# A fused embedding, attention and routed feed-forward kernel: the second feed-forward product and the item/geo product in 64-column tiles, the feed-forward result copied by ScalarE and turned back, and the steps of four engines in another order

## The chip, the core and the metric

The kernel runs on one core of one Trainium2 chip. The core has five engines that run side by side, each through its own list of instructions in order, and that wait for each other on semaphores: TensorE (PE) multiplies matrices and transposes, with weight loads on a track of their own (PEld); VectorE (DVE) and ScalarE (ACT) do elementwise work and read the accumulator memory PSUM; GpSimd (POOL) does elementwise work on SBUF and issues the gathers; SyncE (SP) issues the other transfers. The metric is the device time of one execution in microseconds (us). Lower is better.

## What is computed

128 sequences of 128 tokens each. A token's id picks a row of 152 numbers from a table (64 of an item embedding, 64 of a geo table, 24 of a visit table). Then, per token:

```python
item_h = gelu(item_emb @ w_item + b_item)          # exact gelu
geo_h = gelu(fourier_feat @ w_geo + b_geo)
visit_h = gelu(visit_feat @ w_visit + b_visit)
cat = concatenate([item_h, geo_h, visit_h])
fused = layer_norm(gelu(cat @ w_fuse + b_fuse)) * gamma + beta
h = item_emb + 0.1 * fused * (id != 0)
h = h + attention(layernorm(h))                    # 4 heads of 16 within a sequence, softmax, Wo
x3 = layernorm(h)
weights = x3 @ wr + br                             # one number per token
# in each sequence the 63 tokens with the largest weights are chosen; for them
y = (gelu(x3 @ w1 + b1) @ w2 + b2) * weights       # tanh gelu
out = h + x3 + (y for the chosen tokens, else 0)
```

All of it is float32; only the attention result is rounded to bfloat16 on its way to Wo.

## The kernel before

The 128 sequences are worked in 32 groups of four. Tokens lie on the 128 partitions, so a group is a tile of 128 x (4 x 64). The function `step(i, ...)` of each engine is one turn of a software pipeline, in which five groups are in work at once: group a = i+2 is embedded (gathered rows transposed to `ig_in` and `vi_in`, item and geo product, gelu to `cat`, fuse product, gelu to `fused`, transposed to `ft`, first layer norm, result `R`), group b = i+1 is normalized and gets q, k and v, group c = i gets its attention scores, group e = i-1 its attention result, and group d = i-2 its layer norm, routing weights and feed-forward. Each engine's order is written out by hand in its `step`. `pipeline` runs the first turns unrolled, the middle ones in a loop of two turns, and the last ones unrolled; "late" turns (i of 32 and 33) have no group c left. Every `wait(engine, name, ...)` is a semaphore wait that holds all that stands behind it on that engine.

Names that matter below. On PE: the scores S (line 863, waits for all four `exp` of the turn before), the item/geo product (871), the attention values (808), the fuse product of `catv` and `cat` (890 and 892; `w_fe` and `w_fo` are 128 columns wide, half of them zero), the transposed maxima (908), q (915), k (920), x3 transposed (927), the transposed attention result "ot" (760), `fused` transposed to `ft` (941), the first feed-forward product (951), v (958), the scores transposed (826), the second feed-forward product (784: `hid` is the weights, eight matmuls of 64 columns moved, written as two instructions each) and the Wo product (774). On DVE: statistics and moments (`st` 507, `mv` 514, `ve` 517), centring (`c`, 525), scaling (`x` or `s`, 529), the row maxima (`neg_max`, 612, four per turn), `k_s` (672), `o_t` (680), `rm` (704), the result of the embedding `R` (709, which lets POOL go on), `W` (716), `Y` (603), `idx` (619). On POOL: the reciprocal roots `rs` (313, one for each of three layer norms), four gathers (305), `gv` (331), `u` in two steps (319, 324: the part of R that needs no layer norm), `xw` = x3 times wr (371), and `R` + x3 (374).

Behind the last turn stands the routing. It has two parts: sequences 0 to 111, whose selection DVE makes in turns 30 and 31, and sequences 112 to 127, whose selection comes after the last turn. For each, `W` is transposed (794), seven rounds of an 8-wide maximum with replacement follow (557, 558), then `select` (lines 563 to 576), a transpose to `coef` (801 and 582), and the sums `add_routed` on DVE (593, 597) and POOL (353, 357): Y times coef, added to R, stored by SP. The second selection can start when `W` of the last group is there, and that needs `xw` of the last group from POOL. The functions that the change touches, and what calls them:

Of the kernel before, what the change touches and what calls it, by code (L numbers as in the profile page):

```python
# [32 lines left out]
ALU = mybir.AluOpType  # L33
# [3 lines left out]
P = 128  # L37
# [30 lines left out]
    ("w_ig", P), ("w_vi", 2 * P), ("w_fe", P), ("w_fo", P), ("w_fv", P), ("w_2", 2 * D),  # L68
    ("w_o", D), ("ident", P),
    ("gamma", D), ("beta", D), ("bv", D), ("b2", D), ("wr", D), ("br", 1),  # L70
    ("b_ig", 1), ("b_vi", 1), ("b_fu", 1), ("b_q", 1), ("b_k", 1), ("b_1", 2),
# [8 lines left out]
def build(nc, ids, table, packed, out):  # L80
    with ExitStack() as ctx:
# [3 lines left out]
        def sem(name):  # L85
# [58 lines left out]
        hid = sb("hid", [P, 2, GT])  # L144

# [33 lines left out]
            "hid_ready", "f2_ready", "y_ready",  # L179
# [117 lines left out]
        def _(pool):  # L297
# [62 lines left out]
            def step(i, odd, half):  # L360
# [5 lines left out]
                if on(a):  # L366
                    rstd(ve1, rs1, "ve1_ready", "rs1_ready", a)
                if on(d):
# [5 lines left out]
                    pool.tensor_tensor(of(R, d), of(R, d), x3[:, :, :], ALU.add  # L374
                                       ).then_inc(S["r_ready"], 1)
                if on(nxt):
                    visit(nxt, 1 - odd, half + 1 + odd)
                    base(nxt, 1 - odd)
                if on(a):
                    rstd(ve2, rs2, "ve2_ready", "rs2_ready", a)  # L380

                if type(i) is int and i >= NG - 1:
                    pool.wait_ge(coef_ready, 1)
                    wait(pool, "y_ready", 1, TAIL // GB - 1)
                    last = len(POOL_SUMS) - 1
                    for n in (range(2, last) if i > NG else (i - NG + 1,)):
                        add_routed(n)
# [8 lines left out]
        def _(act):  # L396
# [11 lines left out]

            def step(i, odd, half):
                a, b, c, e, d = i + 2, i + 1, i, i - 1, i - 2  # L410
                if on(a):
                    wait(act, "gt_ready", 1, a)
                    act.activation(ig_in[:, :], bank[4][:, :], ACT.Copy).then_inc(S["gt_out"], 1)
                    wait(act, "vt_ready", 1, a)
                    act.activation(vi_in[0:GB * VD, :], bank[5][0:GB * VD, 0:P], ACT.Copy
                                   ).then_inc(S["vt_out"], 1)
                    wait(act, "ig_ready", 1, a)
                    act.activation(cat[:, :], bank[6][:, :], ACT.Gelu, bias=w["b_ig"]  # L418
                                   ).then_inc(S["cat_ready"], 1)
                    wait(act, "vi_ready", 1, a)  # L420
# [11 lines left out]
                if on(b):  # L432
                    wait(act, "xt_ready", 1, b)
                    ends(act, "v_ready", 1, b - 1)
                    act.activation(x2t[:, :], bank[4][:, 0:2 * P], ACT.Copy).then_inc(S["x2t_ready"], 1)
                if on(c):
# [3 lines left out]
                                   ).then_inc(S["max_t_ready"], 1)  # L440
# [596 lines left out]
```

## Time and profile before

| | |
|---|---|
| median of 3 runs | 539.45 us (537.14 to 543.65) |
| the profiled execution: device time | 540.11 us |
| its span in the trace | 538.1 us |
| PE busy | 469.0 us (87%) |
| DVE busy | 436.6 us (81%) |
| ACT busy | 373.7 us (69%) |
| POOL busy | 344.6 us (64%) |
| chain of work that ended last, by engine | DVE 39%, PE 23%, issue 19%, POOL 9%, ACT 4% |

The busy share is a mean over stages. From about 72 to 462 us the kernel is in its even turns; behind them come the routing and the last groups, in which the granted TensorE clock falls to half (0.5 in the last tenth of the span, that is 1.2 of 2.4 GHz). "Issue" in the chain is time in which an engine waited for nothing that the profile shows.

### The profile page before, as it was taken

What the parts mean: (1) busy time and instruction counts of PE and PEld (TensorE: products, weight loads), DVE (VectorE), ACT (ScalarE), POOL (GpSimd) and SP (SyncE); (2) the same over time, 40 slices, a digit from 0 to 9 for tenths busy, and PEclk for the clock granted to TensorE, in tenths of its full rate; (3) what the DMA queues carried; (4) which work ended last, traced back from release to release, by engine and by line L of the source; (5) the groups of instructions that cost most, each with busy time, mean ns of one, the idle gap of its engine ahead of it and who ended that gap; (6) DMA issues with size and microseconds to landing.
All of it is one profiled execution on the core that took longest, in us unless ns stands there. A gap on an engine that the chain in (4) does not pass through costs nothing.

```text
span 538.1 us, 16134 instructions
## 1 busy us (share of the span) xinstructions
PE 469.0 (87%) x5636; PEld 364.6 (68%) x5636; DVE 436.6 (81%) x1657; ACT 373.7 (69%) x630; POOL 344.6 (64%) x410
## 2 busy tenths in 40 slices
PE   0677799999999999999999999999998999977753
PEld 0455677777777777777777777777776777755642
DVE  1256788889888988888888889888887889877787
ACT  0325677877778888888877777777787888744630
POOL 5466567666766776677776766677766777321664
PEclk9989999999999999999999999999999999986555
DMA  3111111111111111111111111111111111000344
GB/s 106 23 24 25 26 27 25 25 25 21 20 19 19 21 21 24 24 24 24 24 24 24 24 24 21 20 18 20 20 19 24 24 24 24 1 2 3 79 117 117
DMA packets 23716, 15.80 MB, mean 29 GB/s; under 512 B 18832, under 2 KB 21520, under 8 KB 23568
## 3 DMA queue, kind: packets, MB, share of 16 engines
q0 software_dynamic: 6144, 9.97, 12.6%
q1 hardware_dynamic: 17552, 5.58, 3.8%
q8 instruction: 11, 0.18, 0.1%
q14 instruction: 9, 0.07, 0.0%
HBM read 11.08 MB, written 4.19 MB: 28 GB/s over the span
## 4 chain that ended last, share of the span: by engine, by line
DVE 39%; PE 23%; issue 19%; POOL 9%; ACT 4%; DVEq 3%; DMA 2%; POOLq 0%; ACTq 0%; SPq 0%
DVE st L507 7%; DVE neg_max L612 6%; POOL rs L313 5%; DVE mv L514 5%; PE psum L915 4%; DVE s L529 4%; PE psum L920 3%; DVE rm L704 2%; ACT prob L464 2%; DVE R L709 2%; POOL G L305 2%; PE psum L927 2%; DVE x L529 2%; PE psum L863 2%; PE psum L871 1%
## 5 line engine op out<-in xcount | busy, mean ns | idle before, releaser
L313 POOL TENSOR_TENSOR rs<-ve,minus_half 128x4 f32<-128x4 f32 x96 | 101.0, 1052 | 104.6 <-DVE ve L517 104.0
L305 POOL DMA_INDIRECT G<-table,idx x128 | 125.2, 978 | 40.3 <-issue 36.6
L612 DVE TENSOR_REDUCE neg_max<-psum 128x4 f32<-128x512 f32 x128 | 84.3, 681 | 3.6 <-PE psum L863 3.6
L784 PE MATMUL psum<-wt,hid 128*128 128x64 f32 x512 | 68.8, 291 | 2.0 <-ACT hid L457 2.0
L784 PEld LDWEIGHTS psum<-wt,hid 128*128 128x128 f32 x512 | 64.5, 205 | 5.9 <-ACT hid L457 2.4
L464 ACT ACTIVATE prob<-psum 128x512 f32<-128x512 f32 x128 | 66.1, 602 | 1.9 <-PE psum L826 1.5
L863 PE MATMUL psum<-k_s,q_s 32*128 32x128 f32 x1024 | 39.4, 292 | 12.2 <-ACT prob L464 12.1
L863 PEld LDWEIGHTS psum<-k_s,q_s 32*128 32x128 f32 x1024 | 33.6, 194 | 19.6 <-issue 13.7
L672 DVE TENSOR_SCALAR k_s<-psum,wt 128x512 f32<-128x512 f32 x32 | 24.0, 751 | 26.4 <-PE psum L920 26.4
L464 ACT ACT_TABLE_LOAD x32 | 41.1, 1283 | 5.9 <-PE psum L826 5.4
L457 ACT ACT_TABLE_LOAD x31 | 39.8, 1283 | 7.6 <-PE psum L951 7.1
L457 ACT ACTIVATE hid<-psum,wt 128x512 f32<-128x512 f32 x64 | 40.5, 684 | 5.4 <-PE psum L951 5.0
L507 DVE BATCH_NORM_STATS2 st<-R 128x6 f32 (+1 forms) x256 | 39.3, 216 | 5.3 <-DVE R L709 3.2
L871 PE MATMUL psum<-ig_in,wt 128*128 128x512 f32 x64 | 37.1, 662 | 6.4 <-DVE R L624 3.5
L951 PE MATMUL psum<-x3t,wt 64*128 64x256 f32 x256 | 38.9, 426 | 1.1 <-ACT x3t L451 0.5
L826 PE MATMUL psum<-q_s,k_s 32*128 32x128 f32 x1024 | 38.1, 284 | 1.6 <-DMA q_s<-max_t 0.9
L418 ACT ACT_TABLE_LOAD x30 | 38.5, 1283 | 0.5
L430 ACT ACTIVATE fused<-psum,wt 128x256 f32<-128x256 f32 x32 | 15.2, 475 | 32.8 <-PE psum L892 32.8
L418 ACT ACTIVATE cat<-psum,wt 128x512 f32<-128x512 f32 x32 | 22.0, 687 | 22.5 <-PE psum L871 22.5
L808 PE MATMUL psum<-prob,V 128*32 128x128 f32 x1024 | 36.3, 285 | 0.0
L826 PEld LDWEIGHTS psum<-q_s,k_s 32*128 32x128 f32 x1024 | 31.8, 187 | 6.1 <-DMA q_s<-max_t 1.9
L514 DVE BATCH_NORM_AGGREGATE mv<-st 128x2 f32<-128x6 f32 x384 | 35.5, 154 | 0.2
(112 smaller groups left out, 1073.0 us busy)
## 6 DMA issues: line engine op xcount, KB each, us to landing
out<-R SPq DMA_DIRECT2D x11, 256.0 KB, 2.9
G<-table,idx POOLq DMA_INDIRECT x128
wt<-packed SPq DMA_DIRECT2D x1, 1028.0 KB, 5.0
out<-R SPq DMA_DIRECT2D x2, 512.0 KB, 4.1
q_s<-max_t SPq DMA_DIRECT2D x32, 8.0 KB
out<-R SPq DMA_DIRECT2D x2, 128.0 KB, 2.6
ids_sb<-ids SPq DMA_DIRECT2D x1, 64.0 KB, 1.9
```

Of the source, the lines that this page charges most:

```text
L305: pool.indirect_dma_start(G[par][:, b, :], None, table, bass.IndirectOffsetOnAxis(ap=idx[par][:, b:b + 1], axis=0),).then_inc(gathered[par ...
L313: pool.tensor_tensor(rs[:, :], ve[:, :], minus_half[:, :], ALU.pow).then_inc(S[dst], 1)
L418: act.activation(cat[:, :], bank[6][:, :], ACT.Gelu, bias=w["b_ig"]).then_inc(S["cat_ready"], 1)
L457: act.activation(by_row(hid[:, m, :]), two_banks((ffn_bank(d), ffn_bank(d) + 1), m), ACT.Gelu_apprx_tanh, bias=w["b_1"][:, m:m + 1]).then_ ...
L464: act.activation(prob[:, :, h, :], bank[h].rearrange("p (b q) -> p b q", b=GB), ACT.Exp, scale=SCALE).then_inc(S["prob_ready"], 1)
L507: last = dve.bn_stats(st[:, b, :], src(b))
L514: last = dve.bn_aggr(mv[:, b, :], st[:, b, :])
L612: dve.tensor_reduce(neg_max[:, GB * h:GB * h + GB], bank[h].rearrange("p (b k) -> p b k", b=GB), AX, ALU.max, negate=True).then_inc(S["max ...
L784: last = mm(bank[ffn_bank(d) + 1][:, s * D:(s + 1) * D], hid[:, m, slot(s)[0]], w["w_2"][:, m * D:(m + 1) * D], start=(m == 0), stop=(m == 1))
L826: last = mm(bank[h][:, tok], k_s[odd][rows, tok], q_s[odd][rows, tok], start=True, stop=True, tile_position=(ROW * h, 0))
L863: last = mm(bank[h][:, tok], q_s[odd][rows, tok], k_s[odd][rows, tok], start=True, stop=True, tile_position=(ROW * h, 0))
L871: mm(bank[6][:, :], w["w_ig"], ig_in[:, :], start=True, stop=True).then_inc(S["ig_ready"], 1)
```

## The change

- **Second feed-forward product.** `w_2` is now the weights (64 columns), `hid` is moved (256 columns), in two column tiles of 64 that write the two halves of the partitions; the result lies transposed. ScalarE copies it to `y_t` and adds `b_2` on the way (new `ffn_copy`), PE transposes it back (new `ffn_back`, two transposes), and DVE only copies it to `Y`.
- **Item/geo part of the fuse product.** One `w_f` of 64 columns in two column tiles in place of `w_fe` and `w_fo`.
- **A table load early.** An ACTIVATE on one element (`table_for`) brings the table of the tanh gelu ahead of `q_s`.
- **Order.** The steps of PE, DVE, ACT and POOL stand in another order, and `moments` is split into `means` and `variances`.

```diff
-    ("w_ig", P), ("w_vi", 2 * P), ("w_fe", P), ("w_fo", P), ("w_fv", P), ("w_2", 2 * D),
+    ("w_ig", P), ("w_vi", 2 * P), ("w_f", D), ("w_fv", P), ("w_2", 2 * D),
...
             def ffn_second(d):
                 wait(pe, "hid_ready", 2, d)
-                for s in range(GB):
-                    for m in range(2):
-                        last = mm(bank[ffn_bank(d) + 1][:, s * D:(s + 1) * D],
-                                  hid[:, m, slot(s)[0]], w["w_2"][:, m * D:(m + 1) * D],
-                                  start=(m == 0), stop=(m == 1))
+                for m in range(2):
+                    for r in range(2):
+                        last = mm(bank[ffn_bank(d) + 1][r * D:(r + 1) * D, 0:2 * P],
+                                  w["w_2"][:, m * D:(m + 1) * D],
+                                  hid[:, m, r * 2 * P:(r + 1) * 2 * P],
+                                  start=(m == 0), stop=(m == 1), tile_position=(0, r * D))
                 last.then_inc(S["f2_ready"], 1)
+            def ffn_back(d):
+                wait(pe, "yt_ready", 1, d)
+                for j in range(2):
+                    last = mm(bank[ffn_bank(d) + 1][:, j * P:(j + 1) * P],
+                              y_t[:, j * P:(j + 1) * P], ident, start=True, stop=True,
+                              is_transpose=True)
+                last.then_inc(S["yb_ready"], 1)
...
+            def ffn_copy(d):
+                wait(act, "f2_ready", 1, d)
+                ends(act, "yb_ready", 1, d - 1)
+                act.activation(y_t[:, :], bank[ffn_bank(d) + 1][:, 0:2 * P], ACT.Identity,
+                               bias=w["b_2"]).then_inc(S["yt_ready"], 1)
...
                     mm(bank[6][:, 0:2 * P], w["w_fv"], catv[:, :], start=True, stop=False)
-                    for n, wf in enumerate(("w_fe", "w_fo")):
-                        last = mm(bank[6][:, 0:2 * P], w[wf],
+                    for n in range(2):
+                        last = mm(bank[6][n * D:(n + 1) * D, 0:2 * P], w["w_f"],
                                   cat[:, :].rearrange("p (r s q) -> p s r q", r=2, s=2)[:, n],
-                                  start=False, stop=(n == 1))
+                                  start=False, stop=True, tile_position=(0, n * D))
...
                 if on(a):
                     rstd(ve1, rs1, "ve1_ready", "rs1_ready", a)
-                if on(d):
-                    wait(pool, "x3_ready", 1, d, alone=True)
-                    wait(pool, "w_ready", 1, d - 1, alone=True)
-                    pool.tensor_tensor(xw[:, :, :], x3[:, :, :],
...
-                    pool.tensor_tensor(of(R, d), of(R, d), x3[:, :, :], ALU.add
-                                       ).then_inc(S["r_ready"], 1)
                 if on(nxt):
                     visit(nxt, 1 - odd, half + 1 + odd)
+                if on(nxt):
                     base(nxt, 1 - odd)
+                if on(d):
+                    wait(pool, "x3_ready", 1, d, alone=True)
+                    pool.tensor_tensor(of(R, d), of(R, d), x3[:, :, :], ALU.add
+                                       ).then_inc(S["r_ready"], 1)
+                if type(i) is int and i >= NG - 1:
...
+                    for n in (range(2, last) if i > NG else (i - NG + 1,)):
+                        add_routed(n)
+                if on(d):
...
+                    pool.tensor_tensor(xw[:, :, :], x3[:, :, :],
```

On ScalarE a turn now runs: `vi_in`, `ig_in`, `cat`, `catv`, `pv_t`, `fused`, `x2t`, `max_t`, `x3t`, the one-element ACTIVATE, `q_s`, `hid` twice, `exp` of heads 0 and 2, `y_t`, `exp` of heads 1 and 3. On PE the order behind the transposed maxima is now x3 transposed, q, `ft`, the first feed-forward product, k, ot, v, the transposed scores, the second feed-forward product, Wo, the transposes back. On DVE the `neg_max` of heads 0 and 2 of the next group close a turn, and those of heads 1 and 3 stand at the start of the next one; `x3` comes ahead of the attention result, and the statistics of `ft` come ahead of `k_s`.

**First place: DVE behind `R` of the embedding, and POOL beside it, in a turn of the loop.** DVE before, from that `R` (ISA and REGISTER_ALU rows are the sequencer's; `R<-R,psum` adds the Wo result):

```order
L709 TENSOR_TENSOR R<-s,u 128x256
...
L716 TENSOR_REDUCE W<-xw 128x4
L603 REGISTER_ALU
L603 TENSOR_TENSOR Y<-psum,wt 128x256
L619 ISA
L619 COPY idx<-idx_all 128x4
L624 ISA
L624 TENSOR_TENSOR R<-R,psum 128x256
L514 BN_AGGR mv<-st 128x2 x4
L517 TENSOR_SCALAR ve<-mv 128x4
L525 TENSOR_TENSOR c<-R,mv 128x256
```

DVE after, from the same instruction:

```order
L746 TENSOR_TENSOR R<-s,u 128x256
...
L648 ISA
L648 TENSOR_TENSOR R<-R,psum 128x256
L548 BN_AGGR mv<-st 128x2 x4
...
L541 BN_STATS st<-R 128x6
L563 TENSOR_TENSOR c<-R,mv 128x256
L554 TENSOR_SCALAR ve<-mv 128x4
L641 REGISTER_ALU
L641 COPY Y<-psum 128x256
```

Between `R` and `Y` there now stand the statistics of a further layer norm, the centring `c` and the variances `ve`. POOL before, one turn of the loop from the gathers:

```order
L305 DMA G<-table,idx 128x152 x4
L313 TENSOR_TENSOR rs<-ve,minus_half 128x4
L371 TENSOR_TENSOR xw<-x,wt 128x256
L374 ISA
L374 TENSOR_TENSOR R<-R,x 128x256
L329 ISA
L331 COPY gv<-G 128x96
L319 ISA
L319 TENSOR_TENSOR u<-valid,b_tenth 128x256
L324 TENSOR_TENSOR u<-u,G 128x256
L313 TENSOR_TENSOR rs<-ve,minus_half 128x4
```

POOL after:

```order
L307 DMA G<-table,idx 128x152 x4
L315 TENSOR_TENSOR rs<-ve,minus_half 128x4
L331 ISA
L333 COPY gv<-G 128x96
L321 ISA
L321 TENSOR_TENSOR u<-valid,b_tenth 128x256
L326 TENSOR_TENSOR u<-u,G 128x256
L376 ISA
L376 TENSOR_TENSOR R<-R,x 128x256
L387 TENSOR_TENSOR xw<-x,wt 128x256
L315 TENSOR_TENSOR rs<-ve,minus_half 128x4
```

`R` + x3 and `xw` moved from ahead of `gv` and `u` to behind them; the first step of `u` waits for DVE's `R` of the embedding, before and now.

**Second place: POOL in the last turn (i = 33).** Before:

```order
L313 TENSOR_TENSOR rs<-ve,minus_half 128x4
L371 TENSOR_TENSOR xw<-x,wt 128x256
L374 TENSOR_TENSOR R<-R,x 128x256
L353 TENSOR_TENSOR Y<-Y,coef 128x512
L357 TENSOR_TENSOR R<-R,Y 128x512
...
L353 TENSOR_TENSOR Y<-Y,coef 128x512
L357 TENSOR_TENSOR R<-R,Y 128x512
L353 TENSOR_TENSOR Y<-Y,coef 128x256
```

After:

```order
L315 TENSOR_TENSOR rs<-ve,minus_half 128x4
L376 TENSOR_TENSOR R<-R,x 128x256
L355 TENSOR_TENSOR Y<-Y,coef 128x512
L359 TENSOR_TENSOR R<-R,Y 128x512
...
L355 TENSOR_TENSOR Y<-Y,coef 128x512
L359 TENSOR_TENSOR R<-R,Y 128x512
L387 TENSOR_TENSOR xw<-x,wt 128x256
L355 TENSOR_TENSOR Y<-Y,coef 128x256
```

The last `xw` moved behind four pairs of routed sums.

**Third place: PE in turn 32.** Before (the attention values come first; 927 is x3 transposed, 760 is ot, 774 Wo, 951 the first feed-forward product):

```order
L808 MATMUL psum<-prob,V 32x128 x16
L817 MATMUL psum<-wt,pv_t 128x128 x4
L927 MATMUL psum<-wt,x 128x128 x2
L760 MATMUL psum<-ident_bf,o 128x128 x4
L774 MATMUL psum<-wo_part,o_t 128x64 x12
L951 MATMUL psum<-x3t,wt 128x256 x4
```

After:

```order
L878 MATMUL psum<-prob,V 32x128 x16
L887 MATMUL psum<-wt,pv_t 128x128 x4
L985 MATMUL psum<-wt,x 128x128 x2
L1011 MATMUL psum<-x3t,wt 128x256 x4
L820 MATMUL psum<-ident_bf,o 128x128 x4
L834 MATMUL psum<-wo_part,o_t 128x64 x12
```

The first feed-forward product moved ahead of ot and Wo, as it did in turn 31.

## Rows read from the trace of the kernel before

**Rows 1.** Stretch: busy us (instructions) of PE, PEld, DVE, ACT, POOL; clock, DMA, GB/s.
```profile
200.00:300.00 100.00, 96.15 (x1228) 75.36 (x1230) 88.08 (x343) 80.65 (x133) 70.67 (x84) 1.00 0.16 22
```

**Rows 2.** Timeline (start, us, what, [idle before]) of PE: maxima transposed, turns 2, 29.
```profile
71.48 0.27 PE L908 MATMUL psum<-wt,neg_max 128*128 128x128 f32 x1
...
461.74 0.27 PE L908 MATMUL psum<-wt,neg_max 128*128 128x128 f32 x1
```

**Rows 3.** Timeline of PE in one even turn, in pieces.
```profile
217.12 0.60 PE L920 MATMUL psum<-x2t,wt 64*128 64x256 f32 x4
217.65 0.44 PE L927 MATMUL psum<-wt,x 128*128 128x128 f32 x2
217.92 0.39 PE L760 MATMUL psum<-ident_bf,o 128*128 128x128 bf16 x4
218.15 0.39 PE L941 MATMUL psum<-wt,fused 128*128 128x128 f32 x2
...
221.37 2.00 PE L784 MATMUL psum<-wt,hid 128*128 128x64 f32 x16
```

**Rows 4.** Timeline of DVE in the same turn, in pieces.
```profile
217.79 0.75 DVE L672 TENSOR_SCALAR k_s<-psum,wt 128x512 f32<-128x512 f32 x1 [0.56 <-PE psum L920]
218.69 0.62 DVE L507 BATCH_NORM_STATS2 st<-psum 128x6 f32<-128x64 f32 x4
...
221.61 0.48 DVE L704 TENSOR_TENSOR rm<-rs,valid 128x4 f32<-128x4 f32 x1 [0.36 <-POOL rs L313]
222.23 0.80 DVE L529 TENSOR_TENSOR s<-t,rm 128x256 f32<-128x256 f32 x1
223.17 0.42 DVE L709 TENSOR_TENSOR R<-s,u 128x256 f32 x1
...
225.06 0.36 DVE L619 COPY idx<-idx_all 128x4 int32 x1
...
229.33 1.28 DVE L612 TENSOR_REDUCE neg_max<-psum 128x4 f32<-128x512 f32 x2
```

**Rows 5.** Timeline of POOL in the same turn, in pieces.
```profile
222.03 0.71 POOL L374 TENSOR_TENSOR R<-R,x 128x256 f32 x1
...
223.86 0.61 POOL L319 TENSOR_TENSOR u<-valid,b_tenth 128x256 f32<-128x256 f32 x1 [0.71 <-DVE R L709]
224.66 0.73 POOL L324 TENSOR_TENSOR u<-u,G 128x256 f32<-128x256 f32 x1 [0.18 <-POOL u L319]
```

**Rows 6.** Timeline of DVE and POOL in an early turn, without group d.
```profile
37.72 0.16 DVE L704 TENSOR_TENSOR rm<-rs,valid 128x4 f32<-128x4 f32 x1
37.91 0.42 DVE L529 TENSOR_TENSOR s<-t,rm 128x256 f32<-128x256 f32 x1
39.89 0.44 DVE L517 TENSOR_SCALAR ve<-mv 128x4 f32<-128x4 f32 x1
...
39.57 0.73 POOL L324 TENSOR_TENSOR u<-u,G 128x256 f32<-128x256 f32 x1
```

**Rows 7.** Timeline of DVE and POOL in the second selection.
```profile
525.33 1.31 DVE L566 TENSOR_SCALAR over<-wt_rank,top 16x128 f32<-16x128 f32 x1
526.52 1.04 POOL L353 TENSOR_TENSOR Y<-Y,coef 128x512 f32<-128x512 f32 x1
526.57 1.07 DVE L567 TENSOR_SCALAR equal<-wt_rank,top 16x128 f32<-16x128 f32 x1
```

**Rows 8.** Timeline of PE, DVE and POOL in turns 32 and 33.
```profile
509.04 0.61 PE L760 MATMUL psum<-ident_bf,o 128*128 128x128 bf16 x4
511.19 2.08 PE L951 MATMUL psum<-x3t,wt 64*128 64x256 f32 x8 [0.20 <-ACT x3t L451]
518.89 0.42 DVE L716 TENSOR_REDUCE W<-xw 128x4 f32<-128x256 f32 x1 [0.83 <-POOL xw L371]
519.50 1.04 POOL L353 TENSOR_TENSOR Y<-Y,coef 128x512 f32<-128x512 f32 x1
...
527.64 1.26 POOL L357 TENSOR_TENSOR R<-R,Y 128x512 f32<-128x512 f32 x1
```

More of the change, by code:

```diff
@@ L416, in step @@
                                    ).then_inc(S["vt_out"], 1)
+                if on(a):
+                    wait(act, "gt_ready", 1, a)
+                    act.activation(ig_in[:, :], bank[4][:, :], ACT.Copy).then_inc(S["gt_out"], 1)
+                if on(a):
                     wait(act, "ig_ready", 1, a)
@@ L440, in step @@
                                    ).then_inc(S["max_t_ready"], 1)
+                if on(d):
+                    wait(act, "x3t_ready", 1, d)
+                    act.activation(x3t[:, :], bank[ffn_bank(d) + 1][:, 0:2 * P], ACT.Copy
+                                   ).then_inc(S["x3t_out"], 1)
+                if type(i) is int and i == NG + 1:
+                    ffn_copy(NG - 2)
+                if on(d) and not late(i):
+                    act.activation(table_for[0:1, 0:1], ident[0:1, 0:1], ACT.Gelu_apprx_tanh)
                 if on(b):
@@ L647, in step @@
                     scale(x2, c2, rs2, "x2_ready")
-                if on(c):
-                    maxima(c, (2, 3))
-                if late(i):
-                    add_routed(1 if i == NG else 4)
                 if on(d):
@@ L770, in project @@
                 else:
-                    ends(pe, "hid_ready", 2, e - 1)
+                    wait(pe, "hid_ready", 2, e - 1)
                 for s in range(GB):
@@ L875, in step @@
                     wait(pe, "vt_out", 1, a)
-                    ends(pe, "y_ready", 1, a - 5)
+                    wait(pe, "y_ready", 1, a - 5)
                     for n in range(2):
@@ L909, in step @@
                        is_transpose=True).then_inc(S["mt_ready"], 1)
+                if on(d):
+                    wait(pe, "x3_ready", 1, d)
+                    ends(pe, "catv_ready", 1, d + 4)
+                    for j in range(2):
+                        last = mm(bank[ffn_bank(d) + 1][:, j * P:(j + 1) * P],
+                                  x3[:, 2 * j:2 * j + 2, :].rearrange("p r d -> p (r d)"),
+                                  ident, start=True, stop=True, is_transpose=True)
+                    last.then_inc(S["x3t_ready"], 1)
                 if on(b):
@@ L955, in step @@
                 if on(b):
+                    ends(pe, "max_ready", GB, b - 1)
+                    for r in range(2):
+                        rows = slice(r * D, r * D + D)
+                        mm(bank[K_BANKS[r]][:, 0:2 * P], w["w_k"][rows, :], x2t[rows, :],
+                           start=True, stop=True, tile_position=(r * D, 0)
+                           ).then_inc(S["k_ready"], 1)
+                if on(e):
+                    attention_t(e)
+                if on(e) and late(i):
+                    project(e)
+                if on(b):
                     wait(pe, "qs_ready", 1, b)
@@ L973, in step @@
                     project(e)
+                if on(d) and not late(i):
+                    ffn_back(d)
             pipeline(pe, step)
@@ L1007 @@
     wf = np.asarray(L0_tok_w_fuse)
[L1008 removed]
+    c["w_f"][:] = wf[:P]
     c["w_fv"][:D, :D] = c["w_fv"][D:, D:] = wf[P:]
```

214 lines of the change are left out of this document (116 added, 98 removed).

## Prediction, made before the result was known

> **What bounds the kernel now.** I read the page first: PE busiest with 87%, DVE 81%, and the chain of work that ended last runs through DVE more than through any other engine. In the even turns PE is busy for 96.15 of 100 us, DVE for 88.08, ACT for 80.65, POOL for 70.67 [rows 1], so the shares say PE. I then measured a turn: from turn 2 to turn 29 the transposed maxima start 390.26 us apart, 27 turns of 14.45 us [rows 2]. Of such a turn PE works 13.9 us by its share, so it has half a microsecond to spare, and the question is which wait ends last. The timelines of PE and DVE, read side by side, show a ring. The last row maximum lets PE transpose the maxima; PE goes on through q, k, x3 and ot to `ft`; the statistics of `ft` then start on DVE 0.15 us after it ends (218.54 to 218.69) [rows 3, 4]. From there DVE goes on almost without a pause to the next last maximum. I cut the ring in three: from the statistics of `ft` (218.69) to the end of the embedding's R (223.59) 4.90 us; from there to the end of the last maximum (230.61) 7.02 us [rows 4]; and the rest of the 14.45, 2.5 us, on PE.
>
> Two things on DVE are slow for no reason of their own. `rm` takes 0.48 and `s` 0.80 [rows 4]; in an early turn, in which POOL has no group d, the same two take 0.16 and 0.42 [rows 6]. In the slow turn POOL's R + x3 runs from 222.03 to 222.74 [rows 5], `s` is issued at 222.23 and ends at 223.03 [rows 4], 0.29 after it. So a DVE instruction that reads two SBUF tensors is held until POOL's instruction is done. It meets small instructions with one tensor too: `ve` took 0.44 while POOL added `u` [rows 6]. And POOL's next instruction gets in between: in the second selection `over` is held, then POOL's Y runs its 1.04 from 526.52 on, and `equal`, that waits for nothing of DVE's own, is held over all of it (1.07) [rows 7]. The holds alternate.
>
> **The change part by part.**
>
> *PE's products.* The second feed-forward product goes from 16 instructions in 2.00 us [rows 3] to 8 of 256 columns in two column tiles. Its nearest row is the first product, 8 instructions of 256 columns in two row tiles, 2.08 at half clock [rows 8], so about 1.04 at full clock: PE gains 1.0. Against it stand two transposes back, 0.27 from start to start like those of x3 [rows 3]. The `cat` product may halve. All of it is PE's time outside the ring's stretch from the maxima to `ft`, and PE has slack, so I price it at nothing; its cover is DVE's 12 us of the ring. Without that cover it would be worth up to 1.1 us a turn (a rival below).
>
> *ScalarE.* Two instructions more a turn (`y_t` and the one-element ACTIVATE). By the mean of its rows, 0.61 (80.65 over 133), that is at most 1.2 us on 11.7 a turn [rows 1]: 12.9, below 14.45. It stays hidden; with no cover it would cost these 1.2. The early table load only moves a load.
>
> *The order from the maxima to `ft`.* k and ot no longer stand ahead of `ft`; x3 and q still do. k is 0.53 from start to start, ot 0.23 [rows 3]: the ring gains 0.76. What is late next is `k_s`, which now waits for k behind the first feed-forward product; DVE reaches it some 1.5 us after `ft`, and k is done about then (the product's 1.04 and k's 0.60), so I price this at nothing.
>
> *The order from `ft` to R.* `k_s` moves into this stretch: +0.75 [rows 4]. POOL has only `gv` between the root for `rm` and the wait for R, so `rm` and `s` run free: -0.32 and -0.38; `rm` is reached later, so its wait of 0.36 for POOL goes [rows 4, 6]. Sum -0.3.
>
> *The order behind R.* Here POOL's R + x3 and `xw` now follow `u`. `u` starts 0.27 after R's end and is done 1.80 after it (223.59 to 225.39) [rows 4, 5]; R + x3 adds 0.71, to 2.5. DVE meanwhile runs two sets of statistics (0.62 each by the like row), the Wo sum (like R's 0.42) and moments, and so comes to `c` (two SBUF tensors) an estimated 2 us after R [rows 4], inside that instruction. `c` is held as `s` was: +0.38. Behind it `xw` of 0.7 gets in, and `ve` is held over all of it, as `equal` was: +0.7. The bounds: nothing, if DVE's two instructions pass together and late; and 1.1. I take 1.1, as rows 7 show this very pattern, and because shifting `c` by a few tenths only trades one hold for the other. x3's scaling moves into this stretch: 0.42 by the like instruction, less the overlap, +0.34. `idx`, held now (0.36 [rows 4] where four columns unheld take 0.16 [rows 6]), goes free: -0.2. The maxima themselves are the same four, since heads 0 and 2 only move over the turn's edge. Sum +1.24.
>
> So a turn changes by -0.76 - 0.3 + 1.24, about +0.15 us, 27 times: +4 us.
>
> *The end.* Three terms, each on the chain to the second selection. (a) In turn 31 ot, and with it `o_t` and the first selection behind it on DVE, now stands behind the first feed-forward product: at most 2.08 [rows 8], less `W`, 0.42 [rows 8], which leaves that place: +1.7. (b) In turn 32 the same: ot ran at 509.04, while the first product, which waits for ScalarE's routed scaling, started at 511.19 and took 2.08 [rows 8]; ot now starts at 513.3. That is 4.2 late; DVE's sums beside it get shorter without POOL next to them, I take +4. (c) In turn 33 POOL's `xw` stands behind R + x3 (0.71) and four pairs of routed sums, which ran from 519.50 to 528.90, 9.4 us [rows 8]. `W`, its transpose and the whole second selection wait for it, and DVE has nothing else: +10.1. In return POOL is silent during the selection, so `over` and `equal` lose their holds (about 1.0 and 0.75 of 1.31 and 1.07 [rows 7]) and the scan behind them one of like size: -2.7. Sum of (c): +7.4. The end in all: +13.
>
> The sum goes on the profiled execution: 540.11 + 4 + 13, about 557. That execution lies 0.7 above the median shown, so against the median it is 556, 3% slower.
>
> **The rivals.**
>
> *The holds don't alternate here* (B): `ve` passes right behind `c`, before `xw` gets in. For it: `c` and `ve` stand back to back with no wait between. Against it: so did `over` and `equal` [rows 7]. Then 0.7 a turn goes, the turn is 13.9, and the sum is 540.1 - 15 + 13 = 538.
>
> *PE is the bound* (C), as its 96% says: then the 1.1 us that its products lose (1.0, and for `cat` an estimated 0.4: four instructions of 256 columns take 0.5 at the 8 per 1.04 above, up to 1.0 where they don't run in pairs; less 0.27) comes off each turn: -30 + 13, so 523. Against it: PE waits for DVE's last maximum in the ring, and its share counts overlapped instructions. This case ends on the faster side, and it decides from a gain of 0.7 us a turn on (13 + 5.4 over 27); below that the end takes it back.
>
> *The column tiles don't run side by side* (D). The Trainium skill, TensorEngine Tiling (Array Packing), section Key Properties, says that changing the tiling mode drains TensorE, and the new order changes it more often. As a mechanism of this kernel: five more changes a turn (into and out of the `cat` tiles, twice round `ft`, and behind the second product). The upper bound for one is the whole step of the two transposes behind k's row tiles, 0.27 from start to start [rows 3], the lower bound nothing. With the second product still at 2.00 and two transposes more, PE's turn is 13.9 + 0.27 + up to 1.35, so 14.2 to 15.5; at 15.1 it is the bound, +0.65 a turn over today, and the sum is 540.1 + 18 + 13 = 571. No row of before has column tiles of 64, so this stays open.
>
> **How the numbers follow.** The forecast (A) has 0.57, with its own range of 547 to 564 from the bounds of its terms: the turn between -0.2 and +0.4, the end between 12 and 15. B has 0.20 (533 to 545), C 0.13, D 0.10. About 1% is what a measurement of this kernel can tell from no change. A and D are slower by over 1%: 0.67; B is within 1%: 0.20; C is faster: 0.13. The range for 8 in 10 takes in A, B's likelier half and D's lower half: 536 to 567.
>
> **What the next profile would show.** An even turn of about 14.6 us between transposed maxima; `rm` near 0.16 and `s` near 0.42; `c` behind the second layer norm near 0.8 and the `ve` behind it near 0.8, ending with POOL's R + x3 and `xw`; the second feed-forward product near 1.0 us; ScalarE below PE and DVE. At the end an idle stretch of DVE of over 9 us before the last `W`, in which POOL runs four pairs of sums, and `over`, `equal` near 0.3. The forecast is wrong if the turn is at or below 13.9, which would say that the holds or the bound were read wrongly, or if the last `W` doesn't wait for POOL's sums.

## The result and the profile after

The changed kernel takes 570.04 us (567.15 to 572.56), the kernel before 539.76 on the same chip: 1.055 times as long, 95% interval 1.051 to 1.059. The forecast was 556, with 567 as the upper end of its range. The direction was right; the slowdown of 17 us that was forecast is a little over half of the 30 us that came.

The profiled execution has a span of 567.4 us against 538.1. The transposed maxima, read as in [rows 2], split the 29.3 us (timeline of PE, turns 2 and 29):

```profile
74.11 0.27 PE L979 MATMUL psum<-wt,neg_max 128*128 128x128 f32 x1
...
480.07 0.27 PE L979 MATMUL psum<-wt,neg_max 128*128 128x128 f32 x1
```

Up to turn 2 it is 2.6 us behind (74.11 - 71.48). The 27 turns take 405.96 us, 15.04 each instead of 14.45: +15.7. From turn 29's maxima to the end it is 87.3 against 76.4: +11.0. The forecast had nothing, +4 and +13. So the end came out about right, and the turns cost four times their forecast. Most of the 27 turns take 15.0 us, before 14.3 to 14.4. One turn is longer in either kernel (17.07, before 15.90); in it the second gather comes 2.1 us late.

Busy time in the same 100 us as [rows 1], same columns:

```profile
200.00:300.00 100.00, 91.22 (x1148) 59.91 (x1143) 83.88 (x329) 81.17 (x140) 68.54 (x81) 1.00 0.14 20
```

Every engine but ScalarE has a smaller share than before. DVE's busy time per turn is level: 12.6 us of 15.04, before 12.7 of 14.45. So the added time is mostly waiting. In one turn, PE in pieces (against [rows 3]):

```profile
215.40 1.08 PE L844 MATMUL psum<-hid,wt 128*64 128x256 f32 x8
...
222.99 0.65 PE L963 MATMUL psum<-cat,wt 128*64 128x256 f32 x4
```

The second feed-forward product takes 1.08 instead of 2.00, and the item/geo product 0.65 instead of 1.03. DVE in the same turn (against [rows 4, 6]):

```profile
208.01 0.15 DVE L667 COPY idx<-idx_all 128x4 int32 x1
...
209.08 0.68 DVE L656 TENSOR_REDUCE neg_max<-psum 128x4 f32<-128x512 f32 x1
...
211.52 0.63 DVE L541 BATCH_NORM_STATS2 st<-psum 128x6 f32<-128x64 f32 x4 [1.01 <-PE psum L1001]
...
213.05 0.16 DVE L554 TENSOR_SCALAR ve<-mv 128x4 f32<-128x4 f32 x1
...
215.64 0.16 DVE L739 TENSOR_TENSOR rm<-rs,valid 128x4 f32<-128x4 f32 x1 [0.79 <-POOL rs L315]
215.95 0.42 DVE L567 TENSOR_TENSOR s<-t,rm 128x256 f32<-128x256 f32 x1
216.53 0.43 DVE L746 TENSOR_TENSOR R<-s,u 128x256 f32 x1 [0.16 <-DVE s L567]
...
218.78 0.94 DVE L563 TENSOR_TENSOR c<-R,mv 128x256 f32<-128x256 f32 x1
219.64 0.68 DVE L554 TENSOR_SCALAR ve<-mv 128x4 f32<-128x4 f32 x1
...
224.10 0.68 DVE L656 TENSOR_REDUCE neg_max<-psum 128x4 f32<-128x512 f32 x1
```

`rm` and `s` run free (0.16 and 0.42), and `c` and the `ve` behind it are held by POOL's instructions (0.94 and 0.68), as forecast. But `rm` waits 0.79 for POOL before it starts, where it had waited 0.36 and was to wait for nothing. POOL's rows say why ([rows 5] has the pieces of before):

```profile
209.28 1.07 POOL L307 DMA_INDIRECT G<-table,idx  x1 [1.52 <-issue]
...
213.16 0.95 POOL L307 DMA_INDIRECT G<-table,idx  x1 [0.30 <-issue]
214.13 1.30 POOL L315 TENSOR_TENSOR rs<-ve,minus_half 128x4 f32<-128x4 f32 x1
...
218.71 0.73 POOL L376 TENSOR_TENSOR R<-R,x 128x256 f32 x1
219.39 0.91 POOL L387 TENSOR_TENSOR xw<-x,wt 128x256 f32<-128x256 f32 x1
```

The reciprocal root at 214.13 is the one that `rm` needs. Its input, the `ve` of 213.05, was ready at 213.21, 0.92 earlier, but four gathers stand ahead of it on POOL, and the first of them started 1.52 after the instruction before it. The profile calls that "issue", a wait that it can't name. What the gather needs is `idx`, which now stands behind the head-1 maximum and ends at 208.16; the gather starts 1.12 later. The turns that are written out ahead of the loop name the releaser. In turn 0 the first gather waits 1.69 for `idx`, where it had 0.18 of idle time before it in the kernel before:

```profile
44.28 1.07 POOL L307 DMA_INDIRECT G<-table,idx  x1 [1.69 <-DVE idx L667]
```

The end (against [rows 7, 8]), DVE and then POOL:

```profile
532.61 0.42 DVE L718 COPY o_t<-psum 128x512 bf16<-128x512 bf16 x1 [4.86 <-PE psum L820]
...
551.13 0.42 DVE L788 TENSOR_REDUCE W<-xw 128x4 f32<-128x256 f32 x1 [10.87 <-POOL xw L387]
...
557.56 0.27 DVE L604 TENSOR_SCALAR over<-wt_rank,top 16x128 f32<-16x128 f32 x1
557.76 0.27 DVE L605 TENSOR_SCALAR equal<-wt_rank,top 16x128 f32<-16x128 f32 x1
```

```profile
541.02 1.04 POOL L355 TENSOR_TENSOR Y<-Y,coef 128x512 f32<-128x512 f32 x1
...
550.37 0.72 POOL L387 TENSOR_TENSOR xw<-x,wt 128x256 f32<-128x256 f32 x1
```

The last `W` waits 10.87 for `xw`, which POOL runs behind four pairs of sums, and `over` and `equal` then run unheld (0.27 each).

### The profile page after: what moved, and what is told of

It reads as the page before. It is cut to its first block, busy times and chain, and to the rows that moved or that the text cites. A ratio compares the mean times of both kernels' runs of the same rounds, so it can differ in the third digit from the quotient of the medians.

```text
span 567.4 us, 15907 instructions
## 1 busy us (share of the span) xinstructions
PE 461.3 (81%) x5444; PEld 303.7 (54%) x5444; DVE 426.1 (75%) x1657; ACT 393.9 (69%) x692; POOL 349.7 (62%) x410
## 4 chain that ended last, share of the span: by engine, by line
DVE 30%; issue 26%; POOL 22%; PE 13%; ACT 4%; DVEq 2%; DMA 1%; POOLq 1%; ACTq 0%
POOL G L307 14%; POOL rs L315 6%; DVE neg_max L656 6%; DVE st L541 5%; DVE ve L554 4%; DVE mv L548 3%; DVE R L746 2%; DVE s L567 2%; ACT prob L424 2%; PE psum L929 2%; DVE Y L641 2%; PE psum L896 1%; PE psum L941 1%; PE psum L878 1%; DVE c L563 1%
## 5 line engine op out<-in xcount | busy, mean ns | idle before, releaser
L315 POOL TENSOR_TENSOR rs<-ve,minus_half 128x4 f32<-128x4 f32 x96 | 103.2, 1076 | 56.8 <-DVE ve L554 55.8
L424 ACT ACTIVATE prob<-psum 128x512 f32<-128x512 f32 x128 | 69.1, 596 | 5.3 <-PE psum L896 1.9
L541 DVE BATCH_NORM_STATS2 st<-psum 128x6 f32<-128x64 f32 x128 | 20.0, 219 | 47.8 <-PE psum L1001 47.8
L896 PEld LDWEIGHTS psum<-q_s,k_s 32*128 32x128 f32 x1024 | 33.3, 190 | 24.4 <-issue 23.1
L941 PE MATMUL psum<-ig_in,wt 128*128 128x512 f32 x64 | 39.8, 707 | 2.0 <-ACT ig_in L443 2.0
L929 PEld LDWEIGHTS psum<-k_s,q_s 32*128 32x128 f32 x1024 | 34.4, 199 | 12.7 <-issue 12.7
L563 DVE TENSOR_TENSOR c<-R,mv 128x256 f32<-128x256 f32 x64 | 39.7, 620 | 0.1
L844 PE MATMUL psum<-hid,wt 128*64 128x256 f32 x256 | 37.4, 416 | 0.0
L454 ACT ACTIVATE pv_t<-psum 128x512 f32<-128x512 f32 x32 | 19.1, 597 | 24.4 <-PE psum L878 24.4
```

The lines of the kernel that those rows point to most:

```text
L315: pool.tensor_tensor(rs[:, :], ve[:, :], minus_half[:, :], ALU.pow).then_inc(S[dst], 1)
L424: act.activation(prob[:, :, h, :], bank[h].rearrange("p (b q) -> p b q", b=GB), ACT.Exp, scale=SCALE).then_inc(S["prob_ready"], 1)
L541: last = dve.bn_stats(st[:, b, :], src(b))
L563: dve.tensor_tensor(dst[:, :, :], src, over_features(mv[:, :, 0]), ALU.subtract).then_inc(S[done], 1)
L896: last = mm(bank[h][:, tok], k_s[odd][rows, tok], q_s[odd][rows, tok], start=True, stop=True, tile_position=(ROW * h, 0))
L929: last = mm(bank[h][:, tok], q_s[odd][rows, tok], k_s[odd][rows, tok], start=True, stop=True, tile_position=(ROW * h, 0))
```

## Experiments

**Theory R**: the turn is a ring of waits that runs through POOL: `idx`, four gathers, root, `rm`, `s`, `R`, the held `c` and `ve`, the maxima, `idx` again. **Rival H**: only the holds of `c` and `ve` make the turn long, and POOL's gathers fill time in which POOL has nothing else to do. For the end, the prediction's terms (a), (b) and (c).

All ratios are to the kernel before on the same chip. "Turn" is the mean from the maxima of turn 2 to those of turn 29, "end" the span less the start of the maxima of turn 31; both of the profiled execution.

| kernel | us | ratio (95%) | turn | end |
|---|---|---|---|---|
| before | 539.76 | 1 | 14.45 | 46.2 |
| changed | 570.04 | 1.051 to 1.059 | 15.04 | 58.5 |
| changed, again | 566.39 | 1.043 to 1.055 | 14.90 | 58.4 |
| e1 `idx` early | 552.49 | 1.017 to 1.029 | 14.32 | 58.5 |
| e2 POOL's old order | 561.83 | 1.039 to 1.044 | 14.72 | 58.2 |
| e3 sums behind `xw` at the end | 559.74 | 1.033 to 1.042 | 14.90 | 51.2 |
| e4 ot ahead at the end | 558.91 | 1.034 to 1.041 | 14.85 | 51.3 |
| e5 = e1 + e3 + e4 | 537.16 | 0.994 to 1.000 | 14.31 | 44.4 |
| e6 = e5, `R` + x3 and `xw` late | 542.10 | 1.002 to 1.008 | 14.43 | 44.3 |
| e7 old products, new order | 574.40 | 1.060 to 1.070 | 15.03 | 59.0 |
| e8 before, `idx` late | 588.30 | 1.084 to 1.093 | 16.10 | 46.3 |
| e9 changed, `R` + x3 and `xw` late | 572.39 | 1.055 to 1.064 | 15.06 | 58.5 |
| e10 = e5, `c` behind `o_t` | 544.80 | 1.006 to 1.012 | 14.65 | 44.5 |
| e11 = e5, `xw` alone late | 534.49 | 0.989 to 0.994 | 14.18 | 44.5 |

**e1: `idx` early.** One DVE instruction moved, from behind the head-1 maximum to behind the `ve` of the second layer norm (with the count of groups shifted by one, and group 1's copy in the prologue).

```diff
-                if on(i + 3):
-                    dve.tensor_copy(idx[1 - odd][:, :], of(idx_all, i + 3) ...
 ...
                     variances(mv2, ve2, "mv2_ready", "ve2_ready", a)
+                if on(i + 4):
+                    dve.tensor_copy(idx[odd][:, :], of(idx_all, i + 4) ...
```

> The changed kernel, with one DVE instruction moved: the copy of the next lookup indices (`idx`) stands behind `ve` of the second layer norm, some 2.5 us earlier in the turn, instead of behind the head-1 maximum. Theory R (ring through POOL): in the changed kernel the first gather starts 1.1 us after `idx` ends and 1.52 us after the root before it; the four gathers end at 214.11, 0.92 us after `ve` of the first layer norm is ready, so the root behind them, and with it `rm` (which waits 0.79), is late by them. Then the first gather follows the root by 0.2 to 0.3 us, `rm` waits less than 0.3, the turn goes from 15.04 to about 14.3, and the time to about 550 us (545 to 555). Theory H (the holds of `c` and `ve` by POOL, and not the gathers, make the turn long): the wait of `rm` turns into another one, the turn stays within 0.1 of 15.04, and the time within 567 to 573.

Measured: 552.49, turn 14.32, both as R had them. Rows of its timeline, POOL and then DVE:

```profile
218.21 1.07 POOL L307 DMA_INDIRECT G<-table,idx  x1 [0.19 <-issue]
...
223.57 1.04 POOL L315 TENSOR_TENSOR rs<-ve,minus_half 128x4 f32<-128x4 f32 x1 [0.55 <-DVE ve L555]
```

```profile
221.70 0.62 DVE L542 BATCH_NORM_STATS2 st<-psum 128x6 f32<-128x64 f32 x4 [0.84 <-PE psum L1002]
...
225.07 0.16 DVE L737 TENSOR_TENSOR rm<-rs,valid 128x4 f32<-128x4 f32 x1
...
225.95 0.42 DVE L744 TENSOR_TENSOR R<-s,u 128x256 f32 x1
```

The first gather follows at once, the root waits for `ve` again and not for the gathers, `rm` waits for nothing. From the statistics of `ft` to the end of `R` it is 4.67 (221.70 to 226.37) instead of 5.44. R holds, H falls.

**e8: the same cause put into the kernel before**, alone: `idx` behind its last two maxima.

```diff
                 if on(c):
                     maxima(c, (2, 3))
+                if on(i + 3):
+                    dve.tensor_copy(idx[1 - odd][:, :], of(idx_all, i + 3) ...
```

> The kernel before, with one edit: DVE's copy of the next lookup indices (`idx`) stands behind its last two maxima instead of at the start of its turn. This puts the suspected cause alone into the other kernel. There the first gather followed the third root by 0.18 (229.53), and `idx` had been there for 4 us; now `idx` is done about 0.2 us behind the maxima's end (230.61), and with the 1.1 us that lay between `idx` and the gather in the changed kernel the first gather starts near 231.9, 2.3 later. Theory R: the four gathers, the root behind them and `rm` come about 2 us later, the turn goes from 14.45 to 16.0 to 16.7: 582 to 600 us. Theory H (the gathers fill slack, and only the holds and DVE's work make the turn): within 1% of the kernel before.

Measured: 588.30, turn 16.10. POOL, then DVE:

```profile
218.93 1.07 POOL L305 DMA_INDIRECT G<-table,idx  x1 [2.46 <-issue]
```

```profile
217.65 0.16 DVE L648 COPY idx<-idx_all 128x4 int32 x1
...
225.03 0.52 DVE L704 TENSOR_TENSOR rm<-rs,valid 128x4 f32<-128x4 f32 x1 [2.33 <-POOL rs L313]
```

From the end of `idx` (217.81) to the gather it is 1.12 again, and `rm` waits 2.33. The end is level with that of the kernel before (46.3 and 46.2). A copy of 0.16 us in the wrong place costs 9% of this kernel.

**e2: POOL's order as before**, in all turns but the last three: `xw` and `R` + x3 ahead of `gv` and `u`.

```diff
+                if on(d) and not (type(i) is int and i >= NG - 1):
+                    ... xw = x3 * wr
+                if on(d) and not (type(i) is int and i >= NG - 1):
+                    ... R = R + x3
                 if on(nxt):
                     visit(nxt, 1 - odd, half + 1 + odd)
```

> The changed kernel, with POOL's `xw` and `R` + x3 back ahead of `gv` and `u` in every turn but the last three (the end of the program as changed). This measures what POOL's new place for them costs and gives. Both theories: `c` back to 0.42 and `ve` to 0.16 (from 0.94 and 0.68), `rm` and `s` back to about 0.48 and 0.80 (from 0.16 and 0.42). Theory R: the gathers still start late, `rm` still waits for the root, the two instructions fill POOL's wait of 1.46 for the gathered rows, and the turn goes from 15.04 to about 14.7: 561 us (555 to 566). Theory H: the holds of `c` and `ve` were the whole of the excess, the turn falls to 14.4 or less: 553 or below.

Measured: 561.83, turn 14.72, as R had it. DVE:

```profile
214.46 0.52 DVE L749 TENSOR_TENSOR rm<-rs,valid 128x4 f32<-128x4 f32 x1 [0.79 <-POOL rs L315]
215.12 0.80 DVE L577 TENSOR_TENSOR s<-t,rm 128x256 f32<-128x256 f32 x1
...
218.32 0.41 DVE L573 TENSOR_TENSOR c<-R,mv 128x256 f32<-128x256 f32 x1
218.65 0.16 DVE L564 TENSOR_SCALAR ve<-mv 128x4 f32<-128x4 f32 x1
```

The wait of 0.79 stays; the holds change sides. On `rm` and `s` they cost 0.74 (0.36 + 0.38), on `c` and `ve` 1.05 (0.53 + 0.52); the difference of 0.31 is, within 0.01, what a turn gains (15.04 to 14.72).

**e3 and e4: the end.** e3 puts POOL's routed sums behind `xw` and the root; e4 puts PE's ot (and the Wo product in turns 32 and 33) ahead of the first feed-forward product from turn 31 on.

```diff
                     rstd(ve2, rs2, "ve2_ready", "rs2_ready", a)
+                if type(i) is int and i >= NG - 1:
+                    ... add_routed(n)
```

```diff
+                end = type(i) is int and i >= NG - 1
+                if on(e) and end:
+                    attention_t(e)
+                if on(e) and late(i):
+                    project(e)
                 if on(d):
                     wait(pe, "x3t_out", 1, d)
```

> The changed kernel, with POOL's routed sums of the last turns put back behind `xw` and the root, as in the kernel before. The prediction's term (c): the last `W` no longer waits behind four pairs of sums, DVE's idle 10.87 us before it falls to about 1, and the holds of `over` and `equal` return (about 2.7 us): 7 to 8 us less, 562.5 us (560 to 565). If instead the sums only move to where the selection then waits for them, less than 2 us are gained (568 to 571).

> The changed kernel, with PE's transposes of the attention result (and in turns 32 and 33 the Wo product) ahead of the first feed-forward product in turns 31 to 33 alone. The prediction's terms (a) and (b): `o_t` in turns 31 and 32 comes 1.7 and 4 us earlier, and the end with it: 5 to 6 us less, 564.5 us (562 to 567). If the sums on DVE or ScalarE's scaling bound that stretch, 0 to 2 us are gained (568 to 571).

Measured: the end falls by 7.3 in e3 (58.5 to 51.2) and by 7.2 in e4. e3, DVE; then e4, DVE:

```profile
538.36 0.42 DVE L788 TENSOR_REDUCE W<-xw 128x4 f32<-128x256 f32 x1 [1.51 <-POOL xw L381]
...
544.79 0.64 DVE L604 TENSOR_SCALAR over<-wt_rank,top 16x128 f32<-16x128 f32 x1
545.36 1.07 DVE L605 TENSOR_SCALAR equal<-wt_rank,top 16x128 f32<-16x128 f32 x1
```

```profile
505.19 0.42 DVE L718 COPY o_t<-psum 128x512 bf16<-128x512 bf16 x1 [0.79 <-PE psum L820]
...
520.22 0.42 DVE L718 COPY o_t<-psum 128x512 bf16<-128x512 bf16 x1 [0.70 <-PE psum L820]
```

In e3 `W` waits 1.51 instead of 10.87, and the holds on `over` and `equal` are back. In e4 `o_t` waits 0.79 and 0.70 instead of 3.46 and 4.86. The medians fell by more, 10.3 and 11.1, to below the ranges that were stated (560 and 562). In the profiled executions the rest is in the turns of the loop, which neither edit touches. That led to the next run.

**The changed kernel again.**

> The changed kernel once more, unchanged. In its first profile nearly every turn of the loop took 15.0 us; in the two runs that changed only the end, turns of 15.0 and of 14.5 were mixed (means 14.90 and 14.85), though their loop is the same. In the 14.5 us turns DVE's `c` started at the same time as POOL's `R` + x3 and took 0.41, and POOL's instruction took 0.99; in the 15.0 us turns it started 0.04 later and took 0.97. If the mixture is chance from execution to execution, this run shows turns of both lengths and 565 to 571 us; if it belongs to the chip or to the program's end, nearly all turns take 15.0 and the time is 569 to 572.

Measured: 566.39, and turns of both lengths, as the first case had it: of its 27 turns most take 15.0, five 14.5 to 14.7. One of each, `c` and `ve` on DVE, then `R` + x3 on POOL:

```profile
382.65 0.41 DVE L563 TENSOR_TENSOR c<-R,mv 128x256 f32<-128x256 f32 x1
382.97 0.69 DVE L554 TENSOR_SCALAR ve<-mv 128x4 f32<-128x4 f32 x1
...
397.13 0.96 DVE L563 TENSOR_TENSOR c<-R,mv 128x256 f32<-128x256 f32 x1
398.01 0.69 DVE L554 TENSOR_SCALAR ve<-mv 128x4 f32<-128x4 f32 x1
```

```profile
382.69 0.95 POOL L376 TENSOR_TENSOR R<-R,x 128x256 f32 x1
...
397.07 0.73 POOL L376 TENSOR_TENSOR R<-R,x 128x256 f32 x1
```

At 382.65 `c` comes 0.04 ahead of POOL: it runs free, POOL is held (0.95), and DVE pays one hold, on `ve`. At 397.13 it comes 0.06 behind: it is held, POOL's `xw` gets in, and DVE pays two. So 0.1 us of order makes 0.5 us of turn. The medians of e3 and e4 lie 2.8 and 5.6 us below their forecasts, and the two measurements of the changed kernel 3.7 apart; a mixture of the two lengths is of that size. It is not all of it: of the 3.8 us between the two profiles' 27 turns, 1.7 is a single early turn (16.56 and 14.89). What makes the mixture, and that turn, differ from one execution to the next stays open.

**e5: e1, e3 and e4 together.**

> The changed kernel with three of the edits together: `idx` early, POOL's routed sums behind `xw` at the end, PE's attention transposes ahead of the first feed-forward product in turns 31 to 33. If the loop (terms on the ring through POOL) and the two places at the end are separate causes, their gains add: a turn of 14.3, and from the last turn's maxima (turn 31) to the end 58.5 - 7.3 - 7.2 = 44 us: 538 us (534 to 543), level with the kernel before. If the two at the end are one chain, the end stays at 51 and the time at 545.

Measured: 537.16, level with the kernel before. The causes are separate and their gains add: in the profiled execution the turn is that of e1 (14.31), and the end went by 14.1 (58.5 to 44.4), where e3 and e4 had given 7.3 and 7.2.

**e7: the products undone, the order kept.**

```diff
-                                  w["w_2"][:, m * D:(m + 1) * D],
-                                  hid[:, m, r * 2 * P:(r + 1) * 2 * P],
+                                  hid[:, m, slot(s)[0]], w["w_2"][:, m * D:(m + 1) * D],
 ...
-                    ffn_back(d)
 ...
-                    ffn_copy(d)
```

> The changed kernel with the two products as before (second feed-forward product in 16 instructions of 64 columns, added to Y by DVE with its bias; item/geo product full width; no copy by ScalarE, no turning back); all the new order stays. The prediction priced the products at nothing, as PE has slack in the ring. Theory R: POOL's ring bounds the turn, so the time stays at 570 (566 to 574), with the second product back at 2.0 us. Rival C (PE is the bound): a turn 1.1 us longer, 595 or more. If ScalarE's two instructions or the later `Y` cost something, it becomes faster: below 566.

Measured: 574.40, 0.4 above the range of R; turn 15.03, the second product at 2.00 again, `rm` waiting 0.79 as in the changed kernel. So the tiles, the copy and the turning back are worth nothing that a turn shows as long as POOL's ring bounds it; with PE as the bound, 595 or more was expected. Behind the turns they are worth something: from the maxima of turn 29 to the end e7 takes 90.4, and the changed kernel 87.3 and 87.4 in its two profiles. What they are worth in e5, where the ring through POOL no longer bounds, was not tried.

**e6, e9, e11: the holds taken away.** e6 (on e5) and e9 (on the changed kernel, all turns but the last three) put `R` + x3 and `xw` behind the root of the second layer norm, and DVE's `W` behind the head-2 maximum. e11 (on e5) moves `xw` alone, and on DVE the third `ve` and `W` behind that maximum:

```diff
                     rstd(ve2, rs2, "ve2_ready", "rs2_ready", a)
+                if on(d):
+                    ... R = R + x3          (e6, e9)
+                if on(d):
+                    ... xw = x3 * wr        (e6, e9, e11)
 ...
+                if on(b):
+                    maxima(b, (2,))
                 if on(d):
                     wait(dve, "xw_ready", 1, d)
```

> The run before this one (three edits), and in addition POOL's `R` + x3 and `xw` behind the root of the second layer norm, where DVE reads PSUM (`Y`, the maxima), with DVE's `W` behind the head-2 maximum. This takes away the holds of `c` (0.76) and `ve` (0.69) without putting them on `rm` and `s`. Theory R with the holds priced at 1.05 to 0.9 a turn, as the prediction did: `c` 0.42, `ve` 0.16, a turn of about 13.5 (13.3 to 13.8), 516 us (510 to 524). If POOL's later third root and gathers then make `rm` wait, the turn is 14.0 or more and the time 530 or more.

> The changed kernel with `idx` left late, and only the holds taken away: POOL's `R` + x3 and `xw` behind the root of the second layer norm in all turns but the last three, and DVE's `W` behind the head-2 maximum. `c` 0.42 and `ve` 0.16 (from 0.94 and 0.68). The holds lie on the same ring as the gathers (DVE reaches `idx` behind them), so if the ring through POOL is all that bounds, the turn goes from 15.04 to about 14.1 and the time to 542 to 546. In the run with three edits taking the holds away gained nothing, as PE's sequence took over at 14.3 to 14.45; if that bound stands here too, the turn ends at 14.4 and the time at 551 to 554. If POOL's later root gives the gain back, it stays at 15.0: 566 to 572.

> The run with three edits (`idx` early, routed sums behind `xw`, attention transposes ahead), with one hold taken away in such a place that no new wait follows: POOL's `xw` behind the root of the second layer norm (so that only `R` + x3 stands in front of DVE's `c` and `ve`), and on DVE the head-2 maximum ahead of the third `ve` and of `W`, so that neither waits for `xw`. In that run `c` took 0.73 and `ve` 0.69. If the holds alternate, as the prediction has it, `c` stays held by `R` + x3 (0.7 to 0.9) and `ve` falls to 0.16, and if DVE's sequence bounds the turn, as the run with `c` behind `o_t` says, the turn goes from 14.3 to about 13.8: 524 us (520 to 529), faster than both kernels. If PE's sequence takes over at 14.2, or the hold goes to `W` or to the third `ve` instead, nothing is gained: 535 to 539.

Measured: e6 14.43 a turn, where the priced holds would have given 13.5; e9 15.06 instead of 14.1; e11 14.18 instead of 13.8, and 534.49 us. In e6 `c` and `ve` are free (0.41 and 0.17), but in the same turn a maximum waits 0.24 for PE's scores, the third `ve` is held (0.41) and `W` waits 0.21 for `xw`. e9's DVE shows where its gain went:

```profile
220.24 0.16 DVE L564 TENSOR_SCALAR ve<-mv 128x4 f32<-128x4 f32 x1
...
223.15 0.42 DVE L800 TENSOR_REDUCE W<-xw 128x256 f32 x1 [0.89 <-POOL xw L399]
```

`ve` is free (and `c`), but `W`, which stands ahead of the next maximum and of `idx`, now waits 0.89 for `xw`: the hold became a wait on the same ring. In e11 less of the gain goes that way (DVE, and POOL's `xw`):

```profile
225.20 0.75 DVE L564 TENSOR_TENSOR c<-R,mv 128x256 f32<-128x256 f32 x1
225.87 0.16 DVE L555 TENSOR_SCALAR ve<-mv 128x4 f32<-128x4 f32 x1
...
227.21 0.73 POOL L383 TENSOR_TENSOR xw<-x,wt 128x256 f32<-128x256 f32 x1
...
228.09 0.42 DVE L791 TENSOR_REDUCE W<-xw 128x256 f32 x1
```

`ve` is 0.52 shorter than in e5, but a turn gains only 0.13. `W` starts 0.15 after the end of `xw` (227.94 to 228.09), 0.29 after the start of the `ve` ahead of it, where in e5 it is 0.07 (226.71 to 226.78): about 0.2 goes to a wait for `xw`, which the profile doesn't name. And in every second turn DVE's reciprocal waits 0.21 to 0.27 for PE's transposed values, so PE's sequence seems close behind. It is the fastest version: 0.991 of the kernel before (0.989 to 0.994).

**e10: `c` behind `o_t`** (on e5), to take PE's 0.59 away.

```diff
-                if on(a):
-                    center(c1, ft, mv1, "c1_ready", a)
 ...
                     dve.tensor_copy(o_t[:, :], ...
+                if on(a):
+                    center(c1, ft, mv1, "c1_ready", a)
```

> The run with three edits (`idx` early, routed sums behind `xw`, attention transposes ahead), and DVE's centring `c` of the first layer norm behind `o_t` instead of ahead of `k_s`. In that run PE waits 0.59 a turn for `o_t` before its scores, and the time from there round to the next scores has little idle: PE's sequence is the next bound. If so, `o_t` 0.33 earlier takes 0.3 off a turn: 13.95, 529 us (526 to 533), faster than both kernels. If DVE's own sequence bounds the turn, nothing changes: 537 (534 to 540).

Measured: 544.80, turn 14.65: a miss for both cases. PE's wait fell to 0.43, but `k_s` still had to wait for k, `t` now waits for `c`, and from the statistics of `ft` to the end of `R` it took 5.04 (222.22 to 227.26) instead of 4.67. This stretch grew by 0.37 and the turn by 0.34, so DVE's own sequence bounds e5.

## Why the prediction came out too small

Its three stretches of the ring, in the turn shown above, with the end of a maximum at 209.76 (209.08 + 0.68). The kernel before is read in the turn of [rows 4], which starts with the end of this maximum, at 216.27:

```profile
214.99 1.28 DVE L612 TENSOR_REDUCE neg_max<-psum 128x4 f32<-128x512 f32 x2
```

- **The last maximum to `ft`**: 1.76 (to 211.52), before 2.42 (216.27 to 218.69): -0.66, forecast -0.76.
- **`ft` to R**: 5.44 (to 216.96), before 4.90: +0.54, forecast -0.3. This is the step that failed: "`rm` is reached later, so its wait of 0.36 for POOL goes". It grew to 0.79. The step looked at when DVE reaches `rm`, and took POOL's root as done by then. The root stands behind four gathers, and these wait for `idx`, which the prediction priced only for its own length ("`idx`, held now, goes free: -0.2") and not for who waits for it. e1 and e8 show it from both sides; with `idx` early the stretch is 4.67, -0.23, next to the forecast.
- **R to the last maximum**: 7.82 (216.96 to 224.78), before 7.02: +0.80, forecast +1.24. The holds came as forecast in kind and nearly in size (`c` +0.52 for 0.38, `ve` +0.51 for 0.7). From start to start the priced items come to about +1.17 (these two, x3 +0.34, `idx` -0.2). The other -0.37 is what the forecast left out, above all the split of `moments`: an `mv` used to be followed after 0.40 by its own `ve` (225.67 to 226.07), and is now followed after 0.29 by another instruction (218.00 to 218.29), twice in this stretch, -0.22. The first statistics start 0.15 after the end of R instead of 0.25, -0.10; the rest is small.

Together +0.68 between these two turns (15.02 and 14.34), and +0.58 in the mean of the 27, instead of +0.15. The 0.43 that a turn lacks, 27 times, is 11.6 of the 14 us by which the forecast fell short. The second measurement of the changed kernel, 566.39, falls just inside the range; the step failed in it as well.

**The rivals.** B, `ve` passing behind `c`, is not what happens. A third case is, in single turns (those of 14.5): `c` comes first and one of the two holds falls away. C and D fall: PE is busy for less (91.22 of 100), the second product takes 1.08 and `cat` 0.65, and e7 finds no gain from them in a turn. That D's 571 lies next to the measured 570 is chance: the column tiles run side by side, and PE is not the bound. The drain at a change of tiling mode that the prediction cited (the Trainium skill, TensorEngine Tiling (Array Packing), section Key Properties) has no price that a run here shows.

**PE's products and ScalarE at nothing**: in the turns e7 agrees with the first. ScalarE stays under 12.3 us a turn (81.17 of 100); that its added work is hidden follows from this share and was not tried by itself.

**The end**: (c) forecast +7.4, e3 gives 7.3. (a) and (b) forecast 5.7, e4 gives 7.2, as `o_t` waited 2.7 and 4.2 longer (3.46 - 0.79, 4.86 - 0.70) where 1.7 and 4 were taken. Turn 31 of the changed kernel shows that (a) left out that ot also waits for that product's own late start, 0.47 for ScalarE:

```profile
510.32 2.08 PE L1011 MATMUL psum<-x3t,wt 64*128 64x256 f32 x8 [0.47 <-ACT x3t L474]
...
512.97 0.42 DVE L718 COPY o_t<-psum 128x512 bf16<-128x512 bf16 x1 [3.46 <-PE psum L820]
```

Undone together, the end is 1.8 shorter than that of the kernel before (44.4 and 46.2), so the rest of the change gives something there, which the forecast didn't have.

**Up to turn 2** the forecast had nothing, and 2.6 us came. That stretch took 71.9 us in e5 and 76.2 in e1 with the same program up to there, so it can't be told from the spread between executions.

## What to carry to other kernels

An instruction is priced by who waits for it, not by its length: list for each moved instruction its readers on the other engines and what stands behind these in their queues. Where a root, a sum or a copy stands behind DMA issues on an in-order engine, it inherits what those issues wait for, and the profile may call that wait only "issue". A hold that is taken away by moving the other engine's instruction is a gain only if nobody waits for that instruction where it stands now.

## What the runs showed of the hardware

Where the first gather on POOL has to wait for its indices, it starts 1.11 to 1.19 us after they are written in the loop (208.16 to 209.28; in e8 217.81 to 218.93), and 0.29 in the written-out turn 0 (43.99 to 44.28); why the two differ was not tried.

When DVE and POOL want SBUF at about the same time, the first to start runs unhindered and the other is held until about its end: 0.04 us ahead, `c` took 0.41 and POOL's `R` + x3 0.95; 0.06 behind, they took 0.96 and 0.73. The Trainium skill, SBUF — State Buffer, section "SBUF: two separate sides", calls the pair of ports that the two share an exclusive lock that the first to start holds for the whole instruction; these rows agree. The forecast had taken the alternation as fixed.
